# Softmax sums of the last heads inverted in two parts, the larger one beside attention, in a one-core AdaLN transformer block

**Trace summary.** One profiled execution on the slowest core, in us unless ns is written; L12 is line 12 of the kernel. 1 busy time (PEld: TensorE's weight loads), 2 busy tenths in 40 slices (PEclk: granted clock), 3 DMA queues, 4 the chain that ended last, 5 costly groups with the idle time before them and its releaser, 6 DMA issues.

```text
span 1848.0 us, 35259 instructions
## 1 busy us (share of the span) xinstructions
PE 1809.8 (98%) x13132; PEld 818.5 (44%) x13133; DVE 1496.0 (81%) x2717; ACT 1484.2 (80%) x1940; POOL 352.1 (19%) x437
## 2 busy tenths in 40 slices
PE   9999999999999999999999999999998999999997
PEld 5533333333333333333333333333325566699996
DVE  6788999999999999999999999999934522254553
ACT  5549999999999999999999999999996511244442
POOL 5645111020000000000000100001000077223332
PEclk8999999999999999999999999999999999999998
DMA  6332122221111111111212111122114723322221
GB/s 222 132 104 78 52 84 68 81 87 46 48 59 41 41 44 44 54 49 47 89 40 87 56 51 48 41 69 73 34 53 151 313 96 120 117 71 74 71 71 48
DMA packets 81127, 145.81 MB, mean 79 GB/s; under 512 B 12546, under 2 KB 47362, under 8 KB 80980
## 3 DMA queue, kind: packets, MB, share of 16 engines
q1 hardware_dynamic: 72108, 118.40, 19.3%
q0 software_dynamic: 7936, 24.01, 3.8%
q10 hardware_dynamic: 936, 1.44, 0.3%
HBM read 92.94 MB, written 50.61 MB: 78 GB/s over the span
## 4 chain that ended last, share of the span: by engine, by line
PE 50%; DVE 40%; ACT 4%; DMA 3%; issue 1%; SPq 1%; POOL 1%; ACTq 0%; POOLq 0%; DVEq 0%
DVE mx L1169 29%; PE ps L1122 10%; DVE mx L1180 9%; PE ps L1860 8%; PE ps L1111 7%; PE ps L1064 6%; PE ps L1410 6%; PE ps L1883 4%; PE ps L1746 3%; ACT prob L1234 3%; PE ps L689 2%; DMA k_high<-qk_parts 2%; PE ps L706 1%; DMA n_rows<-n 1%; SPq L944 1%
## 5 line engine op out<-in xcount | busy, mean ns | idle before, releaser
L1169 DVE TENSOR_REDUCE mx<-ps 128x1 f32<-128x512 f32 x1558 | 986.7, 684 | 20.6 <-PE ps L1064 12.8
L1234 ACT ACTIVATE prob<-ps 128x1024 f32<-128x1024 f32 x1024 | 993.9, 1024 | 5.8 <-PE ps L1111 4.8
L1064 PE MATMUL ps<-k_high,q_high 64*128 64x512 bf16 x2048 | 577.7, 382 | 6.5 <-DVE mx L1169 3.7
L1122 PE MATMUL ps<-prob,vs 128*32 128x512 f32 x4096 | 546.4, 605 | 0.7 <-ACT prob L1234 0.7
L1111 PE MATMUL ps<-q_high,k_high 64*128 64x512 bf16 x2048 | 490.8, 376 | 3.6 <-ACT prob L1234 1.8
L1111 PE MATMUL ps<-q_low,k_low 34*128 34x512 bf16 x2048 | 491.0, 377 | 0.0
L1064 PEld LDWEIGHTS ps<-k_high,q_high 64*128 64x128 bf16 x2048 | 143.4, 93 | 561.0 <-DVE mx L1169 439.8
L1180 DVE TENSOR_REDUCE mx<-unit_sb 128x1 f32<-128x512 f32 x490 | 330.7, 675 | 0.0
L1215 ACT COPY unit_sb<-ps 128x512 f32<-128x512 f32 x490 | 288.1, 588 | 8.6 <-PE ps L1064 8.4
L1111 PEld LDWEIGHTS ps<-q_low,k_low 34*128 34x128 bf16 x2048 | 143.5, 94 | 117.1 <-issue 0.3
L1263 POOL CAST mb<-turned_sb 16x128 bf16<-16x128 f32 x32 | 9.0, 281 | 850.5 <-ACT turned_sb L1222 833.2
(11 more groups left out here) (164 smaller groups left out, 1464.6 us busy)
## 6 DMA issues: line engine op xcount, KB each, us to landing
k_high<-qk_parts SPq DMA_DIRECT2D x126, 128.0 KB
qk_parts<-parts SPq DMA_DIRECT2D x32, 384.0 KB, 3.3
k_low<-qk_parts SPq DMA_DIRECT2D x128, 64.0 KB
head_out<-head_out_sb SPq DMA_DIRECT2D x32, 256.0 KB, 10.8
q_high<-qk_parts SPq DMA_DIRECT2D x126, 64.0 KB
sorted_in<-zero_row POOLq DMA_DIRECT2D x13, 390.0 KB, 6.8
xs<-sorted_in SPq DMA_DIRECT2D x39, 130.0 KB
q_low<-qk_parts SPq DMA_DIRECT2D x64, 64.0 KB
```

The source lines that it names most:

```text
L1064: pe.matmul(ps[:, ring.bank((n, m, u)), :], q_high[p][mine, t * P:(t + 1) * P], k_high[p][mine, c * CH:(c + 1) * CH], start=True, stop=Tru ...
L1122: mm = pe.matmul(ps[32 * j:32 * j + 32, 7, :], vs[buf(h)][:, kt, :], prob[:, kt % 2, j * CH:(j + 1) * CH], start=(kt == 0), stop=(kt == KT ...
L1169: dve.tensor_reduce(mx[n % 2][:, at, c:c + 1], ps[:, ring.bank(what), :], AX.X, ALU.max).then_inc(s_ring, 1)
L1234: act.activation(prob[:, kt % 2, :].rearrange("p (u c n) -> p u c n", u=2, c=2)[:, :, half, :], ps[:, 2 * half:2 * half + 2, :], ACT.Exp). ...
```

**Old kernel.**

| what | value |
|---|---|
| median of three runs | 1850.56 us (1846.8 to 1853.37) |
| the profiled execution, its own time | 1850.2 us |
| span of its profile | 1848.0 us |
| mean granted TensorE clock | 0.992 |
| PE busy | 1809.8 us (98%) |
| DVE busy | 1496.0 us (81%) |
| ACT busy | 1484.2 us (80%) |
| POOL busy | 352.1 us (19%) |

**Computes.**

```python
h = _layernorm(x) * (1 + ca) + sa                       # x: (2, 2048, 256) f32
energy = einsum("nqhd,nkhd->nhqk", Q, K) / sqrt(16)      # Q, K, V = lora_linear(h), 16 heads of 16
out = einsum("nhqk,nkhd->nqhd", softmax(energy), V)
x = x + ga * lora_linear_o(out)                          # the merge
h = _layernorm(x) * (1 + cb) + sb
x = x + gb * (swiglu_shared(h) + swiglu_of_top_expert(h * sigmoid(max_logit)))
```

**Change tried.** Heads 24 to 31 are split. The sums of heads 24 to 29 are fetched once head 29 is stored (in the sync queue's turn of head 30, with their outputs), inverted in one piece of 96x128 by VectorE right behind its last `negate`, loaded back in turn 30 and multiplied in by GpSimd on 96 partitions. Heads 30 and 31 have a tile of their own, `sums_last` of 64x64: head 30's sums and output come from DRAM in turn 31, head 31's straight from `head_out` in SBUF, so that head 31 is no longer stored to DRAM. VectorE inverts that tile ahead of the first residual and multiplies the 32 rows of each chunk with it one chunk earlier than before. Heads 16 to 23 are inverted in four pieces of 128x32 in place of eight of 64x32. The sync queue loads `wgT` behind the store of x1 chunk 2 and no longer ahead of that of chunk 0.

```diff
-FIRST_AT, NEXT_AT = 17, 24
+FIRST_AT, NEXT_AT, REST_AT = 17, 24, 30
+PIECE = 64
+        sums_last = r("sums_last", [2 * CPB * CH // PIECE, PIECE])
-        SUM_HEADS = ((0, H), (H, H + H // 2), (H + H // 2, NH))
+        SUM_HEADS = ((0, H), (H, H + H // 2), (H + H // 2, NH - 2))
+        SUM_CUTS = (2, 4, 4)
+        SUM_COLS = ((0, CH // 2), (CH // 2, CH // 4), (3 * CH // 4, CH // 4))
+        SUMS_IN = [16 * sum(SUM_CUTS[:part + 1]) for part in range(3)]
+        PIECES = (8, 4, 1)
...
-        def invert(dve, part, first=0, last=PIECES):
+        def invert(dve, part, piece):
+            first, last = SUM_HEADS[part]
+            col, w = SUM_COLS[part]
+            w //= PIECES[part]
+            mine = sums[0:SUM_CUTS[part] * CPB * (last - first), col + piece * w:col + (piece + 1) * w]
+            dve.wait_ge(s_sums, SUMS_IN[part])
+            dve.reciprocal(mine, mine).then_inc(s_rl, 1)
+        def fetch_last_sums(sp, n, rows_of_sums):
+            at = (n - (NH - 2)) * CPB * CH // PIECE
+            sp.dma_start(sums_last[at:at + CPB * CH // PIECE, :],
+                         rows_of_sums.rearrange("j (h w) -> j h w", w=PIECE)).then_inc(s_sums, 16)
+        def store_last_inverse(sp):
+            sp.wait_ge(s_rl, sum(PIECES) + 1)
+            sp.dma_start(rl_dram[CPB * (NH - 2):CPB * NH, :].rearrange("p (h w) -> p h w", w=PIECE),
+                         sums_last[:]).then_inc(s_rlst, 16)
+        def invert_last(dve):
+            dve.wait_ge(s_sums, SUMS_IN[2] + 32)
+            dve.reciprocal(sums_last[:], sums_last[:]).then_inc(s_rl, 1)
...
                 head_store(plus(h, -1))
+                if num(h) == REST_AT:
+                    fetch_sums(sp, 2)
+                    for c in range(CPB):
+                        load_heads(sp, o_in[c], c, 1, 1, s_oin, H // HALF - 2)
...
+                if n == REST_AT:
+                    store_inverse(sp, 2)
+                    sp.wait_ge(s_rlst, SUMS_IN[2])
+                    for c in range(CPB):
+                        load_inverse(sp, c, 1, 1, s_oin, H // HALF - 2)
+                if n == REST_AT + 1:
+                    sp.wait_ge(s_hstore, 16 * NH)
+                    fetch_last_sums(sp, NH - 2, o_dram.rearrange("n (j r) t -> (n j) r t", r=32)[
+                        CPB * (NH - 2):CPB * (NH - 1), DH, :])
+                    for c in range(CPB):
+                        load_rows_of(sp, o_in[c], NH - 2, o_dram[NH - 2, 32 * c:32 * c + DH, :], s_olast)
...
-            head_store((0, NH - 1))
+            sp.wait_ge(s_head, NH)
+            fetch_last_sums(sp, NH - 1, head_out[DH:P:32, :])
+            for c in range(CPB):
+                load_rows_of(sp, o_in[c], NH - 1, head_out[32 * c:32 * c + DH, :], s_olast)
...
-                    if m % 4 == 0 and n in (FIRST_AT + 3, NEXT_AT + 3):
-                        invert(dve, int(n == NEXT_AT + 3), m // 4, m // 4 + 1)
+                    if n == FIRST_AT + 3 and m % 4 == 0:
+                        invert(dve, 0, m // 4)
+                    if n == NEXT_AT + 3 and m % 8 == 0:
+                        invert(dve, 1, m // 8)
             negate(dve, NH - 1)
+            invert(dve, 2, 0)
...
                 split_maxima(pool, step, n)
+            pool.wait_ge(s_oin, 16 * 8 * CPB)
+            for c in range(CPB):
+                hold(pool)
+                pool.tensor_tensor(o_in[c][0:LAST_ROWS, 1, :], o_in[c][0:LAST_ROWS, 1, :], l_in[c][0:LAST_ROWS, 1, :],
+                                   ALU.mult).then_inc(s_on, 1)
+        LAST_ROWS = (H // HALF - 2) * DH
+        def load_last_inverse(sp, c):
+            inv = rl_dram.rearrange("(n j) t -> n j t", j=CPB)[NH - 2:NH]
+            sp.dma_start(l_in[c][LAST_ROWS:P, 1, :], inv[:, bass.ds(c, 1), :].to_broadcast([2, DH, CH])
+                         ).then_inc(s_olast, 16)
...
-            fetch_sums(sp, 2)
-            last_heads(0)
-            last_heads(1)
-            store_inverse(sp, 2)
-            last_heads(2)
-            last_heads(3)
-            sp.wait_ge(s_rlst, 96)
+            store_last_inverse(sp)
+            sp.wait_ge(s_rlst, SUMS_IN[2] + 16)
             for c in range(CPB):
-                last_inverse(c)
-            sp.wait_ge(s_carried, carried_before(NH - 1, PAIRS))
-            sp.dma_start(wgT[:], io["wgT"]).then_inc(s_shared, 16)
+                load_last_inverse(sp, c)
             store_x1(0)
             store_n2(0)
             store_x1(1)
             store_n2(1)
             store_x1(2)
+            sp.wait_ge(s_carried, carried_before(NH - 1, PAIRS))
+            sp.dma_start(wgT[:], io["wgT"]).then_inc(s_shared, 16)
...
-                pe.wait_ge(s_on, min(g + 1, CPB) if g < CPB else 2 * CPB)
+                pe.wait_ge(s_on, g + 1 if g < CPB else CPB + g + 1)
...
             def divide(c):
-                dve.wait_ge(s_olast[c], 32)
-                dve.tensor_tensor(o_in[c][:, 1, :], o_in[c][:, 1, :], l_in[c][:, 1, :],
+                dve.wait_ge(s_olast, 16 * 3 * CPB)
+                mine = slice(LAST_ROWS, P)
+                dve.tensor_tensor(o_in[c][mine, 1, :], o_in[c][mine, 1, :], l_in[c][mine, 1, :],
                                   ALU.mult).then_inc(s_onlast, 1)
...
+            invert_last(dve)
             residual(0)
             moments2(0)
             factors(0)
-            invert(dve, 2)
             for g in range(1, NCH):
                 residual(g)
                 moments2(g)
                 factors(g)
-                if 2 <= g < NCH - 2:
-                    divide(g - 2)
+                if g < CPB + 1:
+                    divide(g - 1)
```

More of the change, by code:

```diff
@@ L80 @@
 X_AT, XB_AT = 2, 4
-FIRST_AT, NEXT_AT = 17, 24
+FIRST_AT, NEXT_AT, REST_AT = 17, 24, 30
+PIECE = 64
 WARM = 5
 PER_CHUNK = (PAIRS + BESIDE) // CPB
-PIECES = 8
 def wait(eng, semaphore, n):
@@ L417, in block_kernel @@
         s_on = sem("s_on")
-        s_olast = [sem(f"s_olast{c}") for c in range(CPB)]
+        s_olast = sem("s_olast")
         s_onlast = sem("s_onlast")
@@ L906, in block_kernel, with sum_cuts @@
         plus = lambda h, k: (h[0], h[1] + k)
-        SUM_HEADS = ((0, H), (H, H + H // 2), (H + H // 2, NH))
-        def sum_halves(part):
+        SUM_HEADS = ((0, H), (H, H + H // 2), (H + H // 2, NH - 2))
[3 more added lines that the diff above has]
+        PIECES = (8, 4, 1)
+        def sum_cuts(part):
             first, last = (CPB * h for h in SUM_HEADS[part])
-            n, w, at, col = last - first, CH // 2, (0, 0, P // 2)[part], (0, CH // 2, CH // 2)[part]
-            return [(sums[at + h * n:at + (h + 1) * n, col:col + w], slice(first, last), slice(h * w, (h + 1) * w))
-                    for h in range(2)]
+            n, (col, w) = last - first, SUM_COLS[part]
+            return [(sums[h * n:(h + 1) * n, col:col + w], slice(first, last), slice(h * w, (h + 1) * w))
+                    for h in range(SUM_CUTS[part])]
         def fetch_sums(sp, part):
             sp.wait_ge(s_hstore, 16 * (SUM_HEADS[part][1] + 1))
-            for dst, pairs, cols in sum_halves(part):
+            for dst, pairs, cols in sum_cuts(part):
                 sp.dma_start(dst, o_dram.rearrange("n (j r) t -> (n j) r t", r=32)[pairs, DH, cols]
@@ L924, in store_inverse @@
         def store_inverse(sp, part):
-            sp.wait_ge(s_rl, PIECES * (part + 1))
-            for src, pairs, cols in sum_halves(part):
+            sp.wait_ge(s_rl, sum(PIECES[:part + 1]))
+            for src, pairs, cols in sum_cuts(part):
                 sp.dma_start(rl_dram[pairs, cols], src).then_inc(s_rlst, 16)
-        def invert(dve, part, first=0, last=PIECES):
[L931 to L935, removed]
+        def invert(dve, part, piece):
[16 more added lines that the diff above has]
+            dve.reciprocal(sums_last[:], sums_last[:]).then_inc(s_rl, 1)
         def stack_high(eng, h, u, done=None):
@@ L1022, in prepare @@
                 if n == FIRST_AT + 3:
-                    sp.wait_ge(s_rlst, 32)
+                    sp.wait_ge(s_rlst, SUMS_IN[0])
                     for c in range(CPB):
@@ L1033, in prepare @@
                 if n == NEXT_AT + 3:
-                    sp.wait_ge(s_rlst, 64)
+                    sp.wait_ge(s_rlst, SUMS_IN[1])
                     sp.wait_ge(s_on, CPB)
@@ L1335, in attend_gpsimd, with load_heads, load_rows_of, load_inverse @@
                 split_maxima(pool, step, n)
[L1338 to L1346, removed]
-                         ).then_inc(done, 16)
+            pool.wait_ge(s_oin, 16 * 8 * CPB)
[3 more added lines that the diff above has]
+                                   ALU.mult).then_inc(s_on, 1)
+        def load_heads(sp, dst, c, b, k, done, n=H // HALF):
+            heads = o_dram[bass.ds(b * H + k * (H // HALF), n)]
+            sp.dma_start(dst[0:n * DH, k, :], heads[:, bass.ds(32 * c, 32), :][:, 0:DH, :]).then_inc(done, 16)
+        def load_rows_of(sp, dst, n, rows_of_head, done):
+            at = n % (H // HALF) * DH
```

(7 more changed lines are left out.)

**Outcome.** Change in run time: -0.21%.

| | before | after |
|---|---|---|
| median of 12 runs each, taken side by side | 1849.18 us | 1845.59 us |
| ratio, with its 95% interval | | 0.9979 (0.997 to 0.9988) |
| the profiled execution, its own time | 1850.2 us | 1844.8 us |
| span of its profile | 1848.0 us | 1843.0 us |
| DVE busy | 1496.0 us | 1493.8 us |

The kernel became faster by 0.21%, 3.9 us by the ratio (2.2 to 5.5 us). The last line of the table is the start of the first matmul of `out_proj` to the start of the first one of `gate_up`: 1400.21 to 1444.88 us before, 1397.51 to 1439.88 us after. The merge gave back 2.3 us.

The account below looks back on a forecast made before the run. The prediction took TensorE to bound the merge (busy 54.74 of 61 us) and the shared SwiGLU behind it. Gains of 4.5 + 1 + 0.5 = 6 us gave 1844.5 us, range 1840.5 to 1850.

Parts of the forecast that it names:

- 4.5 + 1 + 0.5 us: Forecast gains: 4.5 us of TensorE's idle time in the merge, 1 us of its clock loss, 0.5 us from fewer attention inversions.
- What the merge gains reaches the end whole.: Behind the merge the shared SwiGLU keeps TensorE busy for 158.37 of 159 us, so no merge gain should be lost.
- Three waits go: In the merge, waits of 1.75 us (VectorE inversion), 0.91 us (chunk 4's inverses) and 4.52 us (ScalarE, n2 store) should vanish.
- The chunks then follow each other at TensorE's own pace: In the merge, with the waits gone, 4.5 us of TensorE's 6.3 us idle time should come back.
- 1 us of the clock's loss.: TensorE's granted clock of 0.97 loses about 1.8 us in the merge; 1 us should return as the long gap goes.
- 0.5 us for four inversions fewer of 0.34 us.: In a head where VectorE is nearly saturated, four inversions fewer save 1.4 us, of which 0.5 us was counted.
- The one new wait is the small inversion ahead of the first residual: In the merge, 2 us of transfer from 1400.96 us and 0.5 us of inversion end before the residual at 1404.07 us.
- The strongest way to the other side: Head 31's sums gather 5 us or more late, holding VectorE before the first residual: about 1854 us; no chance of its own.
- The weights' later place.: Gate weights load later in the merge's queue, helping n2 chunk 0's store land before its buffer is wanted; no separate size.

**Why the prediction was right in sign and range, and too high in the gain.**

Forecast were 1844.5 us, 6 us less than before; measured were 1845.59 us, and by the ratio to the kernel before 3.9 us less (2.2 to 5.5 us). **The main cause of the gain** is that the sums and outputs of six of the last eight heads left the merge, so that the store of n2 chunk 0 lands before its buffer is wanted and the inversion of 1.75 us no longer stands between VectorE's chunks: ScalarE's wait of 4.52 us for that store is gone, TensorE's gaps there fell from 5.5 to 3.1 us, and the stretch from the first output projection to the first gate matmul from 44.67 to 42.37 us; with the gate weights put back where they were, it was 42.38 us, so it is not their move that shows. Another 0.5 us came from attention. **The main cause of its smallness** is a new wait that the change itself made. It moved the multiplication by the last inverses one chunk earlier on VectorE, ahead of inverses that land at 1411.79 us, 2.70 us after VectorE is ready for them. Undoing that move alone made the stretch 37.43 us and the whole kernel's ratio to the kernel before 0.9948 (0.993 to 0.9965). Of the forecast's terms, 4.5 + 1 + 0.5 us, the profiles gave 2.4 - 0.1 + 0.5 = 2.8 us, less than half; that the time still lay between 1840.5 and 1850 us owes more to the width of that range than to the working.

- *"What the merge gains reaches the end whole."* Right: from the first gate matmul to the end every one of the seven profiled kernels takes 403.1 us, within 0.1 us.
- *Three waits go: the 1.75 us inversion, 0.91 us for the inverses of chunk 4, 4.52 us for a store.* The first and third went as said. The second, the wait for inverses, was not removed but grew: VectorE now waits 2.70 us for them, one chunk earlier, and this was the step that failed.
- *"The chunks then follow each other at TensorE's own pace", 4.5 us of idle time back.* Wrong: 2.4 us came back, as one gap of 3.10 us stayed in another place. The forecast looked at the new order for waits ahead of the first residual only; the inverses' way through DRAM and back was not followed to its landing. The issue times alone would not have shown the wait: by the clock of the trace of before, head 31's outputs leave at 1400.96 us, and with 2 us of gathering, 0.5 us of inversion, 2 us of store and four issues of 0.6 us the last load is issued by about 1407.9 us (an estimate); with a landing of 2 us the inverses would be there at 1409.9 us, before VectorE wants them at about 1411.8 us (1409.09 us in the trace after, which runs 2.7 us ahead). What was missed is the landing, 5.9 us in the trace after. The trace of before had a row that warned of it, though for larger loads on busier DMA engines: 6.6 us from the issue of the first load of inverses to the end of the wait for it.
- *"1 us of the clock's loss."* Wrong here: 1.5 us of low clock before, 1.6 us after. The clock stayed up in all four kernels whose gap was shorter or gone: no gap with the multiplication back in its later place, 0.42 us with the inverses loaded head by head, 0.76 us with the weights moved alone, 2.63 us with the first stores held back.
- *"0.5 us for four inversions fewer of 0.34 us."* Right: 39.94 us between the copies of two heads' outputs in attention became 39.46 us.
- *"The one new wait is the small inversion ahead of the first residual", which ends in time.* Right in its own part (it ended at 1400.67 us, the residual could start at 1401.27 us), wrong in "the one". The 1400.96 us that the forecast calls the start of head 31's copy is the issue of its store to DRAM; ScalarE's copy starts at 1400.34 us. The sum does not change by it.
- *The strongest way to the other side*, that head 31's sums land 5 us late, did not come: they took 1.87 us from issue to the start of the inversion.
- *The weights' later place.* It was counted as a help without a price of its own. Alone in the kernel before it is worth 3.6 us of the merge, since the wait for the store of n2 halves (4.52 to 2.26 us) and the clock stays up. Taken out of the changed kernel it costs nothing (42.38 against 42.37 us): both parts relieve the same store, and then another wait sets the pace.

Why the inverses land late is shown too. It is not the stores behind them: with those held back until the inverses were there VectorE still waited 2.25 us, and the four loads of 64 KB kept the DMA engines 0.12 busy at 41 GB/s. The same bytes cut by head, 16 rows to a load, landed 1.8 us after each issue, with the engines 0.27 busy at 55 GB/s while they were issued; the wait vanished and the stretch took 38.07 us. The Trainium skill, "DMA: Bandwidth & Descriptors", section "Why a DMA increments its semaphore by 16 and not by 1", says that a transfer runs on the largest number of engines up to 16 that divides the slowest dimension (of those longer than 1) of both its sides. The source of a load of two heads has 2 as that dimension, the source of a load by head 16; the trace agrees for the first, with a busy share of 0.12, or two of 16 engines, and for the second as far as the share rose.

Not tried: the multiplication in its later place together with the loads by head; and a wait for each chunk alone. The change makes VectorE's first multiplication wait for the loads of all four chunks, where the kernel before waited for those of one; 256 KB had to land for the 64 KB that were wanted, which at 41 GB/s is 6.4 us against 1.6 us (an estimate; no run shows in what order the four land). How much of the 2.70 us this shared wait makes is open. Nor is it shown why the clock stayed up with 0.47 us less of gap (2.63 us, with the stores held back, against 3.10 us), nor how the gain of 2.3 us divides between the transfers and the 1.75 us inversion that left VectorE's chain.

**What to carry to other kernels.**

When work is moved up by one place in an engine's queue to free a reader sooner, follow its operands' whole way to their landing: the engine's queue is in order, and an operand that comes late holds up all that stands behind it, here 2.7 us on VectorE that became 4.9 us on the path. Look also at how much a wait covers: a count shared by several loads is only reached when the last of them lands. Where several loads or stores relieve the same wait, measure each alone, because they need not add up: here one move gave the merge 3.6 us alone and the whole change 2.3 us. Look at the DMA share of the stretch when a small transfer is slow: here a share of two sixteenths pointed to the shape of the loads and not their size, and the same bytes in another shape landed in time.

**What the runs showed of the hardware.**

- Four loads from DRAM, each of two rows broadcast over 16 partitions, ran together at 41 GB/s with 0.12 of the DMA engines busy; the issue of one took 0.60 us on the sync queue. With one row to a load, broadcast over 16 partitions, the issue took 0.42 us and the landing 1.8 us.
- TensorE's granted clock fell to half after a gap of 3.01 us in the kernel before, 3.10 us in the changed one and 3.16 us in the changed one with the weights put back first, and stayed up after one of 2.63 us with the stores held back. Each fall cost about 1.5 us more, so that 0.47 us less of gap came with 2.1 us less of stretch.
- A reciprocal of 64x256 elements (partitions by elements in each) on VectorE took 1.75 us, of 96x128 0.94 us, of 64x64 0.54 us, and of 128x32 and of 64x32 both 0.34 us: in these rows it goes by the elements in a partition, not by the partitions.
- Profiled runs of kernels whose code is the same up to the merge differ at its start by as much as this change is worth: by 2.6 us between the kernel before and the one that moved the weights alone, and by 3.65 us between the changed kernel and the one with the later multiplication, whose clock stood at 0.96 for one head in mid-attention.
